# One plain unit of the second chunk moves between two Strassen products in every pair but the first

**Profile.** How to read it: one execution, slowest core, us unless ns; L and a number is a source line. 1 busy time by engine, 2 the same in 40 slices (tenths; PEclk the granted TensorE clock), 3 DMA queues, 4 the chain that set the end, 5 groups by cost and what they waited for, 6 DMA issues and landing times.

```text
span 1383.2 us, 18319 instructions
## 1 busy us (share of the span) xinstructions
PE 1327.4 (96%) x5808; PEld 1086.2 (79%) x5808; DVE 1054.0 (76%) x860; ACT 592.8 (43%) x714; POOL 917.6 (66%) x608
## 2 busy tenths in 40 slices
PE   5889999999999999999999999999999999999994
PEld 4767888788887888778887888878888788887883
DVE  6998989659886598866997669975889649896541
ACT  3333445434553335532455334543445434454333
POOL 4665686748768387584877758686586846877381
PEclk9999999999999999999999999999999999999997
DMA  9919578865778566694867929679288774778103
GB/s 235 243 41 256 134 179 235 212 140 124 182 213 213 123 159 193 197 217 87 204 181 215 208 67 221 185 212 210 66 184 237 196 175 101 173 230 215 44 0 122
DMA packets 210307, 236.15 MB, mean 171 GB/s; under 512 B 29986, under 2 KB 193826, under 8 KB 210210
## 3 DMA queue, kind: packets, MB, share of 16 engines
q1 hardware_dynamic: 193666, 198.26, 60.9%
q10 hardware_dynamic: 16544, 36.71, 7.2%
HBM read 201.33 MB, written 33.55 MB: 170 GB/s over the span
## 4 chain that ended last, share of the span: by engine, by line
PE 60%; POOL 13%; DVE 11%; ACT 6%; DMA 4%; issue 3%; ACTq 1%; SPq 0%; DVEq 0%; POOLq 0%
POOL ring_lo L934 13%; PE psum L1003 12%; PE psum L1012 12%; PE psum L1005 12%; PE psum L1047 9%; PE psum L1039 8%; PE psum L1041 8%; DVE wblk L475 3%; ACT x L788 3%; DVE xs L436 2%; DMA out<-x 2%; ACT ring_hi L714 2%; DVE ring_lo L470 2%; DVE x L503 1%; DMA x<-x 1%
## 5 line engine op out<-in xcount | busy, mean ns | idle before, releaser
L934 POOL TENSOR_TENSOR ring_lo<-wblk,ring_hi 128x512 fp32r<-128x512 f32 x328 | 508.2, 1576 | 171.7 <-ACT ring_hi L714 171.6
L934 POOL TENSOR_TENSOR ring_lo<-wcl,ring_hi 128x512 fp32r<-128x512 f32 x248 | 346.9, 1425 | 265.8 <-ACT ring_hi L714 265.8
L714 ACT CAST ring_hi<-wblk 128x1024 fp32r<-128x1024 f32 x228 | 238.9, 1054 | 436.0 <-PE psum L1012 208.3
L1003 PE MATMUL psum<-ring_hi,xc_hi 128*128 128x512 f32 x1024 | 400.1, 391 | 14.2 <-DVE xc_lo L429 14.2
L1005 PE MATMUL psum<-ring_hi,xc_lo 128*128 128x512 f32 x1024 | 399.2, 390 | 0.0
L1039 PE MATMUL psum<-ring_hi,xs 128*128 128x512 f32 x896 | 350.8, 392 | 7.9 <-DVE x L503 7.9
L1041 PE MATMUL psum<-ring_hi,xs 128*128 128x512 f32 x896 | 349.7, 390 | 0.0
L1047 PE MATMUL psum<-ring_lo,xs 128*128 128x512 f32 x896 | 243.8, 394 | 14.8 <-POOL ring_lo L934 14.7
L1012 PE MATMUL psum<-ring_lo,xc_hi 128*128 128x512 f32 x1024 | 255.3, 389 | 0.0
L503 DVE TENSOR_TENSOR x<-psum,x 128x1024 f32<-128x1024 f32 x145 | 173.5, 1214 | 101.9 <-PE psum L1047 55.5
L475 DVE TENSOR_TENSOR wblk<-wblk 128x1024 f32<-128x1024 f32 x128 | 204.5, 1611 | 41.7 <-POOL ring_lo L934 37.8
(11 more groups left out here) (44 smaller groups left out, 576.7 us busy)
## 6 DMA issues: line engine op xcount, KB each, us to landing
raw<-weight SPq DMA_DIRECT2D x1008, 128.0 KB, 3.9
x<-x SPq DMA_DIRECT2D x32, 1024.0 KB, 6.0
out<-x ACTq DMA_DIRECT2D x32, 1024.0 KB, 4.3
raw<-x SPq DMA_DIRECT2D x248, 128.0 KB, 4.1
raw<-weight ACTq DMA_DIRECT2D x16, 128.0 KB, 7.3
raw<-x ACTq DMA_DIRECT2D x8, 128.0 KB, 6.9
ids<-adapter_ids SPq DMA_DIRECT2D x1, 0.0 KB
len_i<-lengths ACTq DMA_DIRECT2D x1, 4.0 KB, 3.5
```

Source lines behind the costliest of these rows:

```text
L714: nc.scalar.copy(ring_hi[:, g % RING, :], unit_source(n, u)).then_inc(hi_ready, 1)
L934: last = nc.gpsimd.tensor_tensor(ring_lo[:, g % RING, half], unit_source(n, u)[:, half], ring_hi[:, g % RING, half].bitcast(F32), ALU.subt ...
L1003: nc.tensor.matmul(acc, xc_hi[:, 2 * w + k, rows], hi, start=first(t) and k == 0, stop=False, skip_group_check=True)
```

**Timings so far.**

- time, median of 3 runs: 1384.08 us (1383.22 to 1385.29)
- profiled execution: own time, span of the trace: 1385.03 us, 1383.2 us
- mean granted TensorE clock: 0.991
- TensorE busy: 1327.4 us, 96%
- VectorE busy: 1054.0 us, 76%
- ScalarE busy: 592.8 us, 43%
- GpSimd busy: 917.6 us, 66%
- chain that ended last: PE 60%, POOL 13%, DVE 11%, ACT 6%, DMA 4%

**Task.**

```python
# x: (8, 512, 2048), weight: (16, 2048, 2048), conv_w: (1, 1, 5), all float32
w = weight[adapter_ids]
x = x + jnp.einsum('bsi,boi->bso', x, w)              # one adapter per sample
# then a gate per row of x:
mask = (arange(2048)[None, :] < length[:, None])
y = jnp.einsum('bet,bt->be', x, mask) / length        # masked row mean
yc = conv1d(y, conv_w, padding=2)                      # 5 taps along the 512 rows
x = x + x * sigmoid(yc)[:, :, None]
```

**Modification.** The third plain unit of the second chunk, ("C", 1, 2), stood behind both units of P7 and just ahead of the fourth; it now stands behind P3 and ahead of P7, and the fourth stays between P7 and P4. The same move is made in the order of the ring, in ScalarE's rounding, in GpSimd's low parts and in TensorE's program. The first pair has its own order and is untouched, and so is VectorE's program.

```diff
 ORDER = [("C", 0, 0), ("C", 0, 1), ("C", 0, 2), ("C", 0, 3), ("P", 2, 0), ("P", 2, 1),
          ("P", 1, 0), ("P", 1, 1), ("P", 5, 0), ("P", 5, 1), ("C", 1, 0), ("P", 6, 0), ("P", 6, 1),
-         ("C", 1, 1), ("P", 3, 0), ("P", 3, 1), ("P", 7, 0), ("P", 7, 1), ("C", 1, 2), ("C", 1, 3),
+         ("C", 1, 1), ("P", 3, 0), ("P", 3, 1), ("C", 1, 2), ("P", 7, 0), ("P", 7, 1), ("C", 1, 3),
          ("P", 4, 0), ("P", 4, 1)]
...
                 if ahead:
                     round_plain_x(b + 1, 0)
+                round_w(n, ("C", 1, 2))
                 round_w(n, ("P", 7, 0))
                 round_w(n, ("P", 7, 1))
                 if ahead:
                     round_plain_x(b + 1, 1)
-                round_w(n, ("C", 1, 2))
                 round_w(n, ("C", 1, 3))
...
                 lo_w(n, ("P", 3, 1))
+                lo_w(n, ("C", 1, 2))
                 lo_w(n, ("P", 7, 0))
                 lo_w(n, ("P", 7, 1))
-                lo_w(n, ("C", 1, 2))
                 lo_w(n, ("C", 1, 3))
...
                 product(n, 3, EPS, False)
+                u = chunk_unit(n, 1, 2)
+                plain(n, u, (2, 3, 0, 1), lambda t: False, False).then_inc(unit_used, 1)
                 pe.wait_ge(acc_read, reads(n, "s2"))
                 product(n, 7, BETA, False)
-                for w in (2, 3):
-                    u = chunk_unit(n, 1, w)
-                    plain(n, u, (2, 3, 0, 1), lambda t: False, w == 3).then_inc(unit_used, 1)
+                u = chunk_unit(n, 1, 3)
+                plain(n, u, (2, 3, 0, 1), lambda t: False, True).then_inc(unit_used, 1)
                 pe.wait_ge(acc_read, reads(n, "s3"))
                 product(n, 4, BETA, False)
```

**Predicted.** The prediction took TensorE, 96% busy, to bound the kernel. Gains of 6.1 and 4.8 us sum to 10.9; less 1.5 us for new waits, 1384.1 us becomes 1374.7 us, range 1370.5 to 1381.

**Outcome.** The kernel now needs 0.7% less time.

The changed kernel takes 1374.25 us (median of 4 runs, 1373.6 to 1375.73), the kernel before 1384.13 us in the same comparison: a ratio of 0.993, 95% interval 0.9912 to 0.9947, so 9.9 us faster. The traced execution has a span of 1372.8 us against 1383.2 us at the same granted clock (0.991).

A forecast was written before the change was run, and what follows sets the result against it.

The forecast's parts named there:

- The main cause: Between P3 and P7: a plain unit, 5.44 us of TensorE, put into GpSimd's run gains GpSimd about 2.5 us ahead of P7.
- The first pairs: At P7's first unit in first pairs: TensorE's 0.87 us wait for GpSimd goes, 7 pairs, 6.1 us.
- The second pairs: At P7 in second pairs: TensorE's 0.6 us wait goes with the plain unit ahead, about 8 x 0.6 = 4.8 us.
- The two waits at P3: At P3 in first pairs: both TensorE waits stay, since GpSimd starts late there and slowly; no gain counted.
- new small waits at P4: At P4, where one plain unit, not two, covers s3: 1.5 us taken off the gain.
- The other side: At P4: VectorE reaches s3 over a plain unit late, stalling 2 us in 8 pairs, 1389 us; chance of slower 0.05.

**Why the prediction was right.**

The forecast was 1374.7 us, in a range of 1370.5 to 1381; 1374.25 us was measured. (Pairs come in twos: a sample's first pair, and its second, in which VectorE also prepares the next sample's x; pair 8 is a first one, pair 9 a second.) The main cause is the one it named: GpSimd makes the low parts of P3 and P7 in one run, more slowly than TensorE uses them, and the plain unit between them gives GpSimd 5.44 us of TensorE's work for one unit of its own. TensorE's 14 waits for GpSimd at P7 are gone from the trace, 5.9 us of gaps in first pairs and 4.3 us in second pairs; net of what TensorE catches up behind a wait they are worth 8.8 of the 11.1 us by which the traces differ.

**That it is the cover, not the company, in first pairs.** The cover is TensorE's work while GpSimd makes the plain unit; the company is what VectorE does beside GpSimd. Before the change, in first pairs, GpSimd made P7's first unit beside a subtraction of weights by VectorE (the second half of T4, which P4 needs); after it, the moved unit meets that subtraction. When the subtraction was put beside P7's first unit again, P7's units took GpSimd 6.05 instead of 5.05 us, no wait came back and the kernel took 1373.29 us. The slow-down of GpSimd makes the wait; the cover hides it. In second pairs the two were not separated. In pair 9 the moved unit takes GpSimd 4.52 us, 0.92 less than TensorE's 5.44, and P7's two units, now beside fewer of VectorE's subtractions, take 7.02 instead of 8.97 us. The wait there was 0.6 us, so by an estimate from these rows either would do.

**That it pays in both kinds of pairs.** With the move in the first pairs of a sample alone the kernel took 1378.48 us, 5.6 less than before; in the second pairs alone 1379.07 us, 5.0 less. The sum, 10.6, is about the 9.9 us of both together.

**Terms that were mis-sized.** The first pairs were put at 7 x 0.87 = 6.1 us. The idle time is right (5.9 us in the trace), but a wait costs less than the idle time ahead of it: the four weight loads behind one take 0.76 us, where they take 0.87 us without one. That leaves 0.76 us a wait, 5.3 us. The second pairs were put at 8 x 0.6 = 4.8 us; the wait exists in seven of the eight, the last one, which prepares no further sample, had none; it is worth some 0.5 us, so 3.5 us.

**A term that was not seen.** The two waits at P3 were said to stay. They do, but the first of them has become shorter, and the wait for ScalarE ahead of P3 (2.1 us of gaps over seven pairs) is gone; together that is 2.1 + 0.6 us of gaps. The same happened when only the second pairs were changed. The traces show a step in between. Some 15 us ahead of P3 VectorE makes a subtraction for x; behind it comes an add that ScalarE waits for before it rounds the weights of P3. VectorE and GpSimd come to that place within 0.1 us of each other. In pair 8 GpSimd's half unit starts first in the kernel before (first two lines), VectorE's subtraction in the kernel after:

```profile
735.59 1.29 POOL L934 TENSOR_TENSOR ring_lo<-wblk,ring_hi 128x512 fp32r<-128x512 f32 x1
735.63 2.33 DVE L436 TENSOR_TENSOR xs<-xs 128x1024 fp32r<-128x1024 f32 x1
...
731.81 1.21 DVE L436 TENSOR_TENSOR xs<-xs 128x1024 fp32r<-128x1024 f32 x1
731.89 2.28 POOL L934 TENSOR_TENSOR ring_lo<-wblk,ring_hi 128x512 fp32r<-128x512 f32 x1
```

GpSimd was first in all seven first pairs of the kernel before and in five of the seven with only the first pairs changed; in these twelve the subtraction takes 2.32 to 2.36 us and ScalarE is late. VectorE was first in the other two, in all seven of the changed kernel (with T4's subtraction put back, too) and in all seven with only the second pairs changed; there it takes 1.21 or 1.22 us and ScalarE is in time. In the kernel before VectorE missed the first place by 0.05 us or less, so a small shift decided this term. Why the move in the second pair shifts the two was not isolated. The order is not the only cause that can make ScalarE late: with both plain units ahead of P7 VectorE was first, and ScalarE was late in seven first pairs all the same.

**A cost that did not come.** 1.5 us was taken off for new small waits at P4, where one plain unit has to cover the add s3, in which VectorE reads P7's result out of the accumulator that P4 uses next. No such wait appears: s3 starts at 763.92 us and takes 1.23, and TensorE is busy with the plain unit until about 769. Taken together: the terms that were seen were 2.1 us too large, the one that was not seen brought some 2.3 us, and 1.5 us came off for nothing. The traces so give 11.1 us, the medians 9.9, where 9.4 was forecast; the sum is closer than its parts, and that is luck.

**The other side.** The risk named was a stall of P4 because VectorE comes to s3 more than a plain unit late. That did not happen. P4 stalls for another reason once no plain unit is left ahead of it: with both plain units ahead of P7 the kernel took 1433.7 us. VectorE is early there (it stands still for 10.58 us in pair 8 until P7 is finished), but nothing covers the add itself, P4 waits 1.7 us in every pair, and VectorE, held up at s3, brings the next pair's weights late too. The prediction had priced P4's stall alone.

**What to carry to other kernels.**

Where an engine that feeds TensorE is slower than TensorE through a run of small units, put a unit with more TensorE work per unit of that feeder into the run, rather than after it. Then look at what the moved unit had covered where it stood: one of two was enough here, and taking both cost 59 us, six times the 9.9 that the first had gained. Price a wait by the distance between the starts of the instructions around it, and an in-order engine's wait by all that stands behind it in its queue.

**What the hardware showed.**

A GpSimd unit (two subtractions of 128x512) takes 2.55 us alone and 3.52 us beside one 128x1024 subtraction of VectorE, which itself takes 2.29 us there and 1.23 us alone (the T subtractions of pair 9 in the kernel before). Both pay when the subtraction starts inside one half of the unit and the next half inside the subtraction. In these rows the one that starts first keeps its own time: in pair 8 GpSimd's half kept 1.29 us and VectorE's x subtraction, 0.04 us behind it, took 2.33 before the change; 0.08 us ahead of a half it took 1.21 after the change, and the half took 2.28. Transposes do not pay: four take 4.63 us beside GpSimd's 5.05 us for two units, which is its speed alone. The Trainium skill, GPSIMD Engine Reference, Key points, says that GpSimd shares its SBUF interfaces with VectorE and contends with instructions that have two SBUF inputs; the traces agree, with these numbers.

After a wait TensorE catches up a little: four weight loads take 0.76 us behind a wait and 0.87 us without one, so each 0.87 us wait cost about 0.76 us.
